# Local attention with routing: where small VectorE work, swap copies and one-hot rows stand

### What is the reference?

```python
def local_attn(x, Wqkv, Wout):
    q, k, v = map(towin, split(x @ Wqkv.T))          # windows of W = 64
    ke, ve = (expand(k), expand(v))                  # the window before, itself, the one after
    attn = softmax(where(valid, q @ ke.T * SCALE, -1e9))
    return (attn @ ve) @ Wout.T

def route(x, routing_token, num_tokens):
    s = x @ routing_token
    def body(ab, _):                                 # 50 iterations
        a, bb = ab
        a = EPS * (logk - logsumexp((s + bb) / EPS))
        bb = -relu(s + a)
        return ((a, bb), None)
    ...
    return top_k(exp((s + a + bb) / EPS), num_tokens)

light = local_attn(_ln(x, ln_w, ln_b), Wqkv, Wout_l)
sq, iq = route(x, rt_q, NQ)                          # 128 of 1024
skv, ikv = route(x, rt_kv, NKV)                      # 256 of 1024
heavy = heavy_attn(x[br, iq], x[br, ikv], skv, ...) * sq[..., None]
out = broadcast(null_q).at[br, iq].set(heavy) + light
```

### Which lines change?

The four copies of a half's swapped values that stood together at t = 0 and t = 2 stay together at t = 0 (first half), and go one tile each to the ends of t = 2 to 5 (second half). The naming of row 3 starts between the row tiles of the input work: each one-hot row is made there or between the first scores, the indices are made in two parts, and their matmuls are spread over eight groups of the projection in place of four. In the descend rows VectorE copies the routing sum out of PSUM (keep_sum) before ScalarE takes its logarithm, TensorE waits for that copy and not for the logarithm, and the sums of the middle tile stand behind the copy of turned probabilities (pTe). The slot between scores and transposes of t = 0 and 1 moves between projection groups, the first scores wait for fewer of the evacuations at once, and a block of small deviations in the cross phase moves from t = 0 to t = 2 of its last row. The diff, cut to its core:

```diff
+                        if last and u == 0:
+                            li.deviations(dve, 0, 0, (B - 1) * TB)
...
-                        if last:
-                            li.deviations(dve, 0, 0, (B - 1) * TB)
...
-        counts, found_ps, ranks_ps = ps[4][:, 0:4], ps[4][:, 16:16 + 2 * R], ps[5][:, 0:R * TB]
+        counts, found_ps, ranks_ps = ps[4][:, 0:4], (ps[5][:, P:P + R], ps[7][:, 16:16 + R]), ps[5][:, 0:R * TB]
+        sum_kept = s.sem("r_sum_kept")
...
-        NAMED = {GH - 3: (0,), GH - 2: (1, 2), GH - 1: (3, 4), GH: (5, 6, 7)}
+        NAMED = {GH - 4: (0,), GH - 3: (1,), GH - 2: (2,), GH - 1: (3,), GH: (4,), GH + 1: (5,), GH + 3: (6,), GH + 4: (7,)}
...
-            def log_sum(of=total):
-
-                act.activation(lnc[:], of[:, 0:1], ACT.Ln, scale=lift).then_inc(ln_made, 1)
+            def log_sum(n):
+
+                act.wait_ge(sum_kept, n)
+                act.activation(lnc[:], kept_sum[:], ACT.Ln, scale=lift).then_inc(ln_made, 1)
...
+            def keep_sum(n, slot, of=total):
+                dve.wait_ge(summed, slot + 2)
+                dve.tensor_scalar(kept_sum[:], of[:, 0:1], 0.0, None, ALU.add).then_inc(sum_kept, 1)
...
-                for r in range(R):
-                    if r >= 2:
-                        dve.wait_ge(found, r - 1)
-                    dve.tensor_tensor(hot[:, r % 2], cols(posT[:, r], P), ranks[:].rearrange("p (o n) -> p o n", o=1).to_broadcast([P, TB, P]),
-                                      ALU.is_equal).then_inc(hot_made, 1)
+
+            def one_hot(r):
+
+                if r >= 2:
+                    dve.wait_ge(found, r - 1)
+                dve.tensor_tensor(hot[:, r % 2], cols(posT[:, r], P), ranks[:].rearrange("p (o n) -> p o n", o=1).to_broadcast([P, TB, P]),
+                                  ALU.is_equal).then_inc(hot_made, 1)
+
+            def index_queries():
+
+                dve.wait_ge(found, B)
+                for b in range(B):
+                    ins = dve.tensor_scalar(IDX[:, 3 * b:3 * b + 1], found_ps[0][:, 2 * b:2 * b + 1], float(N * b), None, ALU.add)
+                ins.then_inc(idx_made, 1)
+            def index_keys():
+
                 dve.wait_ge(found, R)
                 for b in range(B):
-                    dve.tensor_scalar(IDX[:, 3 * b:3 * b + 1], found_ps[:, 2 * b:2 * b + 1], float(N * b), None, ALU.add)
-                    ins = dve.tensor_scalar(IDX[:, 3 * b + 1:3 * b + 3], found_ps[:, 2 * (B + b):2 * (B + b) + 2],
-                                            float(N * b), None, ALU.add)
+                    ins = dve.tensor_scalar(IDX[:, 3 * b + 1:3 * b + 3], found_ps[1][:, 2 * b:2 * b + 2], float(N * b), None, ALU.add)
                 ins.then_inc(idx_made, 1)
-            def swap_values(b, half):
-
-                for m in range(HB):
-                    t = HB * half + m
-                    dve.wait_ge(qkv_evac, NG * b + GROUPS.index((half, "v", m)) + 1)
+            def swap_values(b, tiles):
+
+                for t in tiles:
+                    dve.wait_ge(qkv_evac, NG * b + GROUPS.index((t // HB, "v", t % HB)) + 1)
                     for j in range(2):
                         to, of = slice(W * j, W * (j + 1)), slice(W * (1 - j), W * (2 - j))
                         dve.tensor_copy(VS[to, t], V[of, t].rearrange("p (x j n) -> p x j n", j=2, n=DH)[:, :, j]).then_inc(vs_made, 1)
...
+                    if stage == "name" and t == HB + 1:
+                        name_tokens()
+                        one_hot(0)
+                    if stage == "name" and t == HB + 2:
+                        one_hot(1)
+                    if stage == "name" and t == TB - 1:
+                        one_hot(2)
...
+                    if first and t == TB - 1:
+                        keep_sum(1, -1, first_total)
...
-                    name_tokens()
+                    one_hot(3)
+                    one_hot(4)
+                    one_hot(5)
+                    index_queries()
...
-                    if renewed_here:
-                        first_sum(b * 2 + 2)
                     if t == 0:
-                        swap_values(b, 0)
-                    if t == 2:
-                        swap_values(b, 1)
+                        swap_values(b, range(HB))
+                        if stage == "name":
+                            one_hot(6)
+                            one_hot(7)
+                            index_keys()
...
-                    if renewed_here:
-                        next_sum(update_slot(b, t, 1))
...
                         dve.tensor_copy(flat(pTe[:]), ps[4]).then_inc(pTe_made, 1)
+                    if renewed_here:
+                        first_sum(b * 2 + 2)
+                        next_sum(update_slot(b, t, 1))
...
+                            keep_sum(b * 2 + (t // HB + 2), update_slot(b, t, 2))
                             renew(b * 2 + (t // HB + 2))
...
+                    if 2 <= t < TB - 2:
+                        swap_values(b, (HB + t - 2,))
...
+                    if stage == "name" and n == GH + 2:
+
+                        pe.wait_ge(idx_made, 1)
                     if n >= GH + 3:
                         pe.wait_ge(qkv_evac, NG * b + n - 2)
-                    if stage == "name" and n == GH + 1:
-
-                        pe.wait_ge(idx_made, 1)
...
+                        if t == 0 and j == 0 and p % 2 == 0:
+
+                            pe.wait_ge(qkv_evac, NG * b + GH - 2 + p)
...
-                pe.wait_ge(qkv_evac, NG * b + GH)
                 if first:
                     pe.wait_ge(w_loaded, 16)
-                    pe.wait_ge(ln_made, 1)
+                    pe.wait_ge(sum_kept, 1)
...
+                            if n == fills(t)[GH // 4 - 1]:
+                                slot(t, 1)
...
-                    if t < TB:
-                        slot(t, 0 if renewed_here else 1)
+                    if 2 <= t < TB and not renewed_here:
+                        slot(t, 1)
...
-                            pe.wait_ge(ln_made, b * 2 + (t // HB + 1))
+                            pe.wait_ge(sum_kept, b * 2 + (t // HB + 1))
+                        if stage == "name" and v == 0:
+                            pe.wait_ge(idx_made, 2)
...
-                        if t < TB and renewed_here:
-                            pe.wait_ge(z_made, b * TB + t - 2)
-                            slot(t, 1)
                         pe.wait_ge(pT_made, 2 * (i + 1))
                         for p in range(HP):
                             for j in range(2):
                                 hh = 2 * p + j
                                 if hh == H - 1:
+                                    if t < TB and renewed_here:
+                                        pe.wait_ge(z_made, b * TB + t - 2)
+                                        slot(t, 0)
                                     pe.wait_ge(pTe_made, i + 1)
-                                    if u in (0, HB - 1):
-                                        pe.wait_ge(vs_made, 2 * TB * b + (TB if u == 0 else 2 * TB))
+                                    pe.wait_ge(vs_made, 2 * TB * b + 2 * max(HB, min(u + 2, TB)))
                                 pe.matmul(bank_v[DH * j:DH * (j + 1), P * p:P * (p + 1)], V[:, u, DH * hh:DH * (hh + 1)], pT[:, hh],
                                           start=(p == 0), stop=False, skip_group_check=True)
                         for p in range(HP):
+                            if p == HP // 2 and t < TB and renewed_here:
+                                slot(t, 1)
```

More of the change, by code:

```diff
@@ L735, in windowed_attention @@
         S, D, Wt, J, V_key, LT, EQ = (s.sb(f"r{n}", [P, SEG]) for n in ("S", "D", "Wt", "J", "V", "LT", "EQ"))
+        kept_sum = s.sb("kept_sum", [P, 1])
         smax, T, base, lnc, need, part, own_max, prefix = (s.sb(n, [P, 1]) for n in (
@@ L835, in gather @@
                 if g == 0:
-                    pool.wait_ge(idx_made, 1)
+                    pool.wait_ge(idx_made, 2)
                     for q in range(4):
@@ L910, in batch_row @@
                     if first and n == 7:
-                        act.wait_ge(summed, 1)
-                        log_sum(first_total)
+                        log_sum(1)
                     if first and n == 8:
@@ L941, in batch_row @@
                     if stage == "descend" and t % (TB // 2) == TB // 2 - 1 and t < TB:
-                        act.wait_ge(summed, update_slot(b, t, 2) + 2)
-                        log_sum()
+                        log_sum(b * 2 + t // HB + 2)
                         if t < TB - 1:
@@ L1284, in project @@
                             for t in range(TB):
-                                ins = pe.matmul(found_ps[:, 2 * r:2 * r + 2], hot[:, r % 2, t], tk[:, r, t], start=(t == 0), stop=(t == TB - 1))
+                                ins = pe.matmul(found_ps[r // B][:, 2 * (r % B):2 * (r % B) + 2], hot[:, r % 2, t], tk[:, r, t], start=(t == 0), stop=(t == TB - 1))
```

### What did one profiled run look like?

The page is one execution under the profiler, slowest core; times in us unless marked ns, Lnnn a source line. Parts: engine busy times, 40 slices in busy tenths (PEclk is TensorE's granted clock), DMA queues, the critical chain, the costliest instruction groups (busy, mean ns, idle before and its releaser), DMA issues.

```text
span 898.1 us, 20074 instructions
## 1 busy us (share of the span) xinstructions
PE 828.4 (92%) x7374; PEld 721.1 (80%) x7374; DVE 516.2 (57%) x1501; ACT 517.9 (58%) x2088; POOL 254.6 (28%) x217
## 2 busy tenths in 40 slices
PE   7999988998999699898899988999899898998995
PEld 6789978997999699777788777887788777886774
DVE  1567876676776566843445344454676654544553
ACT  2677757866885688365664457545565345633331
POOL 1143313322231344103340123401243015654000
PEclk8999999999999899998999999999999999999997
DMA  9611100010010010200011000100011003220000
GB/s 263 222 42 36 36 14 20 28 36 12 24 35 35 1 37 24 72 1 1 26 33 40 1 1 31 38 30 1 2 38 48 13 2 124 72 66 24 7 7 12
DMA packets 31686, 34.92 MB, mean 39 GB/s; under 512 B 4144, under 2 KB 29808, under 8 KB 31600
## 3 DMA queue, kind: packets, MB, share of 16 engines
q1 hardware_dynamic: 29920, 30.80, 10.5%
q0 software_dynamic: 960, 2.62, 0.9%
q10 hardware_dynamic: 720, 0.39, 0.2%
HBM read 16.50 MB, written 13.11 MB: 33 GB/s over the span
## 4 chain that ended last, share of the span: by engine, by line
PE 77%; DVE 13%; ACT 5%; issue 3%; DMA 1%; DVEq 0%; POOL 0%; SPq 0%
PE psum L1263 14%; PE psum L685 13%; PE psum L649 8%; PE psum L1371 6%; PE psum L1294 4%; PE psum L1393 4%; PE psum L1401 3%; PE psum L630 3%; PE psum L1350 3%; ACT cross_probs L402 2%; PE psum L581 2%; PE psum L1301 2%; PE psum L665 2%; PE psum L1646 2%; PE psum L597 2%
## 5 line engine op out<-in xcount | busy, mean ns | idle before, releaser
L402 ACT ACTIVATE cross_probs<-psum,cross_mx 128x77 f32<-128x77 f32 x512 | 159.3, 363 | 59.9 <-DVE cross_mx L490 59.7
L849 POOL TENSOR_TENSOR window_E<-window_E,window_wrc 128x768 f32<-128x768 f32 x64 | 92.6, 1466 | 254.1 <-DVE window_wrc L1179 247.3
L322 POOL TENSOR_TENSOR cross_probs<-cross_probs,cross_rc 128x1232 f32<-128x1232 f32 x32 | 72.4, 2261 | 224.6 <-DVE cross_rc L556 224.6
L402 ACT ACTIVATION_READ_ACCUMULATOR cross_probs<-psum,cross_mx 128x1 f32 x512 | 124.5, 245 | 0.0
L896 ACT ACTIVATE window_E<-psum,window_wmx 128x192 f32<-128x192 f32 x256 | 103.8, 441 | 30.0 <-DVE window_wmx L1129 30.0
L685 PE MATMUL psum<-cross_Uhi,cross_pThi 128*128 128x256 f32 x320 | 93.2, 291 | 5.4 <-DVE cross_pTlo L498 5.4
L685 PE MATMUL psum<-cross_Uhi,cross_pTlo 128*128 128x256 f32 x320 | 90.5, 283 | 0.0
L685 PE MATMUL psum<-cross_Ulo,cross_pThi 128*128 128x256 f32 x320 | 90.5, 283 | 0.0
L685 PEld LDWEIGHTS psum<-cross_Uhi,cross_pThi 128*128 128x128 f32 x320 | 61.1, 191 | 7.2 <-issue 4.9
L920 ACT ACTIVATE window_wpT<-psum 128x512 f32<-128x512 f32 x64 | 34.8, 594 | 55.2 <-PE psum L1350 55.1
L1129 DVE TENSOR_REDUCE window_wmx<-psum 128x4 f32<-128x768 f32 x64 | 58.2, 951 | 13.5 <-PE psum L1301 12.9
(11 more groups left out here) (248 smaller groups left out, 1959.1 us busy)
## 6 DMA issues: line engine op xcount, KB each, us to landing
all_XR<-x SPq DMA_DIRECT2D x4, 1024.0 KB, 13.2
x_rows<-cross_x1b SPq DMA_DIRECT2D x32, 128.0 KB, 1.7
all_XR<-cross_x1b SPq DMA_DIRECT2D x32, 128.0 KB, 2.0
z_rows<-all_XR SPq DMA_DIRECT2D x32, 128.0 KB, 1.7
out<-window_outb SPq DMA_DIRECT2D x32, 128.0 KB, 1.7
window_Wst<-WqkvT SPq DMA_DIRECT2D x1, 1536.0 KB, 6.3
cross_WqT<-xWqT SPq DMA_DIRECT2D x1, 1024.0 KB, 13.8
cross_Wo<-xWo SPq DMA_DIRECT2D x1, 1024.0 KB, 14.7
```

The costliest lines, as they stand in the source:

```text
L322: pool.tensor_tensor(pr, pr, cols(rc[:, t % 2], M), ALU.mult).then_inc(probs_made, 1)
L402: ins = act.activation(probs[:, t % 4, at], banks_s[j][:, M * hd - c0:M * (hd + 1) - c0], ACT.Exp, bias=mx[:, t % 2, hd:hd + 1], accum_out ...
L849: pool.tensor_tensor(e, e, cols(rc[:, t % 2, 4 * g:4 * g + 4], 3 * W), ALU.mult).then_inc(probs_made, 1)
```

### How fast was the old version?

| | |
|---|---|
| median of 3 runs | 897.97 us (895.39 to 902.75) |
| profiled execution, its own time | 899.91 us |
| profiled execution, span | 898.1 us |
| TensorE matmul (PE) busy | 828.4 us, 92% of the span |
| VectorE (DVE) busy | 516.2 us, 57% |
| ScalarE (ACT) busy | 517.9 us, 58% |
| GpSimd (POOL) busy | 254.6 us, 28% |
| chain that ended last, by engine | PE 77%, DVE 13%, ACT 5%, issue 3%, DMA 1% |
| mean granted TensorE clock | 0.976 of full speed |

### What happened to the run time?

The edit saved 3.2% of the run time.

The changed kernel took 871.25 us (median of 4 runs, 867.44 to 873.82) beside 899.75 us for the kernel before (median of 4): a ratio of 0.9681, with a 95% interval of 0.9639 to 0.9722. In a second set of runs it took 867.02 us beside 901.01 us: 0.9634 (0.9595 to 0.9674).

A forecast was written before the change was run, and what follows sets the result against it. TensorE was taken as nearly always busy in the local phase, so only its waits and their effect on its clock could be gained: 8.6 + 8 + 3.4 - 4 = 16 us, hence 882 us, range 874 to 892.

The forecast's parts named there:

- The sums: Local phase: TensorE waits of 3.7 us (middle sums), 2.2 (logarithm), 1.6 (evacuation); with one-hot rows 11.3, of which 8 counted.
- The clock: Local phase: granted clock 0.79 over 8 us around a long wait loses 1.7 us; four rows up to 6.8, 3.4 counted.
- The swap copies: Local phase: moved behind the turned probabilities' copy, they free 8.6 us of TensorE waits; 4 us charged for added VectorE work.
- The naming: Local phase: one-hot rows cost 3.8 us, within 11.3 of which 8 counted; their VectorE time moves beside projections.
- The other side: Local phase: maxima pace tiles, 11 us of copies reach TensorE, new waits arise, clock gives nothing: 902 us; chance slower 0.05.

### Why was the prediction right and wrong?

The direction and the chance of faster by over 1% (0.76) were right. The size was not: 16 us were forecast, 28.5 measured in the first set of runs (34.0 in the second), and 871.25 us lies under the range of 874 to 892.

**The main cause of the measured gain is the order of the routing sums against TensorE's work.** These are the small matmuls with which TensorE adds up VectorE's partial results over the partitions, and whose results VectorE or ScalarE needs for its next step. With only this part put back as it was (the copy of the sum ahead of the logarithm, the wait for the logarithm, the order in the middle tile, the slots of tiles 0 and 1, and the first scores' wait), the kernel took 887.7 us against 867.0 of the changed kernel on the same chip: 20.7 us of a gain of 34. The profiled executions show 17.6 us of this between the start of the last cross row and the last local tile. From the kernel before to the changed one, the distances between the starts of the tiles give this part about 13 us of 32. The figures differ in part because the parts act on each other: in the changed kernel with the old order, the middle tile's sum is waited for 2.6 us, in the kernel before 1.8. In part they differ because the half clock falls in other places in each execution. The five moves of this part were put back together only. The traces show what each wait was, but how much the single moves bring is not shown.

Step by step:

- **The sums (priced too low).** The prediction listed 3.7 us of waits on the middle tile's sum, 2.2 on the logarithm and 1.6 on the evacuation of a projection's result ahead of the first scores. Together with 3.8 us for the one-hot rows it counted 8 of these 11.3, without a split; in proportion that is 5.3 of these 7.5. All but 1.1 us went. What it missed are the slots of tiles 0 and 1, which it did not name at all: placed behind all the projection groups, the sums of rows 0 and 1 cost 1.0 us in each row's first two tiles (TensorE waited twice 0.4 us there), and the counts of row 2 about 3.2 us (25.1 to 21.5 us for two tiles, 24.8 with this part put back; TensorE waited twice 1.4 us). A chain from TensorE to VectorE and back was not hidden where both of its matmuls stood at the end (the second count waited 1.43 us); with three projection groups between them nothing waited.
- **The deviations in the cross phase (not priced).** This was a term of zero. A search of the waits over the whole span had the row: TensorE waited 9.4 us for the normalised input, 5.5 of them at once, more than for any other thing. The 4.5 us block of thirteen small operations stood just ahead of it. Moved alone in the kernel before, it brought 8.4 us by the medians (892.6 against 901.0; 3 to 9 us by the interval of the ratio) and 6.3 us in the trace.
- **The clock (priced too low).** The prediction counted 1.7 us for each wait of four on the turned probabilities and took half, 3.4 us. Half clock stood behind other waits too. With the sums put back, a wait of 2.6 us was followed by eight output matmuls that took 3.60 us, at a granted clock of 0.57, where they take 1.97 at full clock. The Trainium skill ("TensorE: Matmul & The Clock Gate", Part 1) has two levels for this clock, 1.2 and 2.4 GHz, and the lower is that of an idle TensorE. The traces agree, with 3.60 and 1.97 us for the same matmuls. What the half clock costs by itself shows in two rows of the kernel before with only the deviations moved: with the same instructions and the same waits, one tile took 8.83 us at full clock and 11.08 at a granted clock of 0.74, another 10.24 and 11.94 at 0.86. Over the whole kernel, the span times the missing share of the clock has a median of 19.8 us in seventeen executions of the kernel before and 3.9 us in six of the changed one on the same chip, 9.6 us in the four of the first set. That makes 16 us of the 34 in the second set, and it is an upper bound: TensorE is not the limit at every moment, and of the 43 us that the profiled execution of the kernel before spent at half clock only 24 stand at waits that the change shortens; the other 19 are at the start and the end of the program, where the changed kernel still has 9. The clock is no separate cause: in the local phase of the ten profiled executions all but one of its half-level stretches stand at a wait of TensorE of 1.4 us or more, and so some of the waits are paid a second time. The attempt to fill a wait with transposes put them where TensorE did not wait, and only made the kernel slower (883.4 us against 873.8).
- **The swap copies (right in mechanism).** 8.6 us of waits became 1.9. The charge of 4 us for the copies at their new place had the right size, 4.8 us in the distances between tiles (3.4 in row 2 and 1.4 in row 3), but in row 2 the reason was only partly VectorE's own work: beside GpSimd's multiplications a copy takes up to 1.44 us there in place of 0.29. VectorE's counts come later by it: TensorE waited 4.6 us for them, and 0.2 us with the copies put back. With the swap copies moved ahead of GpSimd's multiplications, the kernel took 863.6 us, 3.4 less. In rows 0 and 1, where TensorE waits for no counts, the long copies cost nothing in sum: by that move tiles 2 to 4 became 0.5 us shorter and the tiles behind them 0.5 us longer.
- **The naming (priced at 2.7 us, by the same proportion).** The waits of 3.8 us on the one-hot rows stood for more than themselves: the time from the last tile of row 2 to the first of row 3 fell by 7.5 us, and 2.3 came back in the next tiles, where the last two one-hot rows and the indices now stand between the first scores. Net 5.2. With the naming alone put back the local phase was 5.3 us longer; by the medians the kernel took 1 to 6 us more, which the intervals do not separate from nothing.
- **The other side** (maxima pace the tiles, 902 us) did not come: from tile 2 on, the tiles are as long as before or shorter in rows 0 and 1, and longer only in row 2 (3.4 us) and late in row 3 (1.4 us).

The step that failed is thus the scope of the sum: the five waits that it listed were taken away, all but 3 us of them, but a part of the diff outside the local phase and a reordering of slots within it were given no price, and the clock too small a one. In the distances between tiles, which hold waits and clock together, the sums brought about 13 us where some 5 were counted, the deviations 6.3 where nothing was, the naming 5.2 where 2.7 were, and the swap copies 3.7 where 8 were (8.6 less 4 for the copies, and 3.4 for the clock). So two terms that were too small or missing were partly made up by one that was too large.

For the single parts the intervals of the medians are wide (3 to 4 us each way). The places rest on one or two profiled executions of each kernel, whose stretches repeat within 0.1 us wherever the code and the clock are the same. The sizes are less sure: where the half clock falls elsewhere, two tiles of the same code differ by up to 2.7 us, and the local phase by 2.9 us.

### What carries over to other kernels?

Price every hunk of a diff from the waits of the whole span, also the one that looks like a stray move: the longest single wait here (5.5 us) belonged to it. When a small result goes from TensorE to VectorE and back, put real matmuls between the two ends of the loop, and count a TensorE wait that has a half-clock stretch behind it in the trace as its length plus up to half of that stretch. When small VectorE work is moved into a gap, look at what GpSimd does in that gap.

### What did the runs show of the hardware?

- VectorE's copy of 64 x 256 elements took 0.29 us alone. Beside a GpSimd multiplication it ended about 0.15 us after that one did, so that two copies took 2.13 us in place of 0.61, and the slowest of all 1.49 us. The 128 x 4 operation behind them took 0.57 us beside GpSimd's addition and 0.17 where GpSimd was idle.
- The half clock followed some waits and not others of the same length. In the kernel before it came behind waits of 2.54, 2.54 and 2.25 us on the copy of the turned probabilities, and behind one of 1.43 us on a count of row 2; it did not come behind the 2.23 us on the one-hot rows at 715 us, where the granted clock from 715 to 727 us was 1.00. With the deviations alone moved it was the other way round in part: no half clock behind the 2.53 us on the turned probabilities in row 0, but one behind the same 2.23 us on the one-hot rows (0.86 over 12 us). Executions of one kernel differ in it: ten of the changed kernel had granted clocks from 0.984 to 0.999 and spans from 862.0 to 872.0 us.
- The same instructions with the same waits took 8.83 us at full clock and 11.08 us at a granted clock of 0.74, and 10.24 and 11.94 us at 0.86.
- A gather of the chosen tokens landed after 2.7 to 2.8 us (median of twelve) in eight kernels, and after 3.7 us in the one with 44 more matmuls; no run tells why.
